# Four-column scatter bursts on GpSimd, and 192 instead of 152 columns placed by TensorE

**Profiler page.** One profiled execution on the slowest core, in us unless ns is written; L12 is line 12 of the kernel. 1 busy time (PEld: TensorE's weight loads), 2 busy tenths in 40 slices (PEclk: granted clock), 3 DMA queues, 4 the chain that ended last, 5 costly groups with the idle time before them and its releaser, 6 DMA issues. The chain is left out here.

```text
span 2846.6 us, 47492 instructions
## 1 busy us (share of the span) xinstructions
PE 2543.5 (89%) x13089; PEld 1991.0 (70%) x13089; DVE 2130.6 (75%) x4111; ACT 1684.7 (59%) x3734; POOL 1327.7 (47%) x1289
## 2 busy tenths in 40 slices
PE   7999599998799999887899998597999999977887
PEld 4588355554488999747799995366888888756676
DVE  9698599998536888653388883756999999866667
ACT  2499488882225777502377771233888888745560
POOL 1777200006404776550276776415777777710211
PEclk9999799999899999998899999798999999978999
DMA  2310000004344444323444546315888888940301
GB/s 89 83 31 2 13 0 0 0 4 149 131 176 108 143 136 128 106 72 138 130 145 143 141 107 90 106 56 180 278 278 275 278 274 280 233 98 2 106 1 44
DMA packets 127025, 338.46 MB, mean 119 GB/s; under 512 B 25511, under 2 KB 39786, under 8 KB 126894
## 3 DMA queue, kind: packets, MB, share of 16 engines
q0 software_dynamic: 61024, 172.89, 21.2%
q1 hardware_dynamic: 65870, 163.93, 17.8%
HBM read 243.04 MB, written 85.84 MB: 116 GB/s over the span
## 5 line engine op out<-in xcount | busy, mean ns | idle before, releaser
L1856 POOL DMA_INDIRECT x_got<-table_dram,src_idx x376 | 419.4, 1116 | 117.3 <-issue 90.2
L779 POOL DMA_INDIRECT feature_rows<-in_edge_attr,ids x376 | 370.2, 985 | 117.3 <-issue 110.0
L1986 DVE TENSOR_TENSOR msg<-bank,x_got 128x512 f32<-128x512 f32 x376 | 252.8, 683 | 67.9 <-PE bank L1881 48.8
L1330 DVE TENSOR_TENSOR pt_low<-bank,pt_high 128x640 fp32r<-128x640 f32 x320 | 248.7, 818 | 66.6 <-ACT pt_high L1294 65.0
L782 POOL COPY ids<-id_idx 128x136 uint32 (+2 forms) x5 | 1.2, 242 | 632.3 <-DVE id_idx L897 347.8
L730 ACT ACTIVATE hot_rest<-hot_dst,slot_w 128x128 bf16<-128x128 bf16 x864 | 272.5, 399 | 38.8 <-DVE hot_dst L690 38.8
L1294 ACT CAST pt_high<-bank 128x640 fp32r<-128x640 f32 x320 | 206.5, 697 | 100.6 <-PE bank L1247 100.6
L1324 DVE CUSTOM_DVE_ANT_0 p<-bank,log_counts 128x1254 f32<-128x1254 f32 x160 | 232.7, 1455 | 24.4 <-PE bank L1231 24.3
L1935 ACT ACTIVATE msg_high<-msg 128x512 fp32r<-128x512 f32 x329 | 206.8, 628 | 71.2 <-DVE msg L1986 71.2
L195 POOL DMA_INDIRECT slots_dram<-rec,pos x168 | 187.9, 1118 | 106.1 <-issue 105.8
L1966 DVE SCALAR_TENSOR_TENSOR msg_low<-msg,msg_high 128x512 fp32r<-128x512 f32 x329 | 223.7, 680 | 0.0
(11 more groups left out here) (415 smaller groups left out, 6668.6 us busy)
## 6 DMA issues: line engine op xcount, KB each, us to landing
features_dram<-feature_parts POOLq DMA_DIRECT2D x94, 512.0 KB
edge_got<-features_dram SPq DMA_DIRECT2D x94, 512.0 KB, 4.8
qk_dram<-qk_high SPq DMA_DIRECT2D x16, 640.0 KB, 3.0
qk_dram<-qk_low SPq DMA_DIRECT2D x16, 640.0 KB, 4.2
keys<-qk_dram SPq DMA_DIRECT2D x32, 320.0 KB, 5.0
queries<-qk_dram SPq DMA_DIRECT2D x32, 320.0 KB, 6.9
queries_low<-qk_dram SPq DMA_DIRECT2D x32, 320.0 KB, 8.6
acc_a<-zeros SPq DMA_DIRECT2D x1, 6400.0 KB
```

The lines of the kernel that those rows point to most:

```text
L779: pool.indirect_dma_start(out=rows[:, g % 2, j * ED:(j + 1) * ED], out_offset=None, in_=self.a.edge_attr_128, in_offset=bass.IndirectOffse ...
L1330: dve.tensor_tensor(p_low[:, made % 3, :, columns], unit(u).rearrange("p (j n) -> p j n", n=P), p_high[:, made % 3, :, columns].bitcast(F3 ...
L1856: pool.indirect_dma_start(out=xg[:, g % XRING, j, :], out_offset=None, in_=k.table_dram, in_offset=bass.IndirectOffsetOnAxis(ap=k.src_idx[ ...
L1986: dve.tensor_tensor(msg[:, j, :], k.bank[:, 2 + j, :], xg[:, r, j, :], ALU.add).then_inc(added_x, 1)
```

**Timings so far.**

| | before |
|---|---|
| median of 3 runs | 2856.94 us (2850.82 to 2858.29) |
| profiled execution, its time | 2848.39 us |
| profiled execution, its span | 2846.6 us |
| mean granted TensorE clock | 0.948 |
| busy: PE, DVE, ACT, POOL | 89%, 75%, 59%, 47% |
| slot table scattered and placed | about 65 to 307 us of the span |
| POOL `DMA_INDIRECT slots_dram<-rec,pos` | x168, 187.9 us busy |
| PE `MATMUL bank<-row_hot,col_part` | x760, 155.9 us busy |

**Reference program.**

```python
x = _layernorm(x + _L0_gnn_ref(x, L0_gnn_wc, L0_gnn_wn, L0_gnn_bias, edge_index), axis=-1)
x = _layernorm(x + _L1_gnn_ref(x, edge_index, ...), axis=-1)
x = _layernorm(x + _L2_gnn_ref(x, edge_index, edge_weight, L2_gnn_W, L2_gnn_b), axis=-1)
x = _layernorm(x + _L3_gnn_ref(x, edge_index, edge_attr_128, ...), axis=-1)
# in _L0_gnn_ref:
alpha = x @ wc
beta = x @ wn
sums = jax.ops.segment_sum(beta[dst], src, num_segments=x.shape[0])
```

**Modification.**

`PE_COLS` goes from 152 to 192, so that 128 columns are scattered and 192 placed. The scatters use one semaphore, and at every fourth one GpSimd waits until all before it have landed. On VectorE the last steps of the tile bookkeeping (`place3`, `blk`, `chosen`, `moves`) move behind the loop over the columns, and the sums of the dense products move ahead of them.

```diff
 BY_ACT = ((list(enumerate(PARTS_OF))[1:]), (list(enumerate(PARTS_OF))[2:]))
 ACC_BY_ACT, BY_DVE_LAST = 20, 5
-PE_COLS = 152
+PE_COLS = 192
+BURST = 4
...
     for n, c in enumerate(range(first, EC)):
-        i, u = n // 16, n // 8 % 2
-        if n % 8 == 0 and i:
-            pool.wait_ge(scattered[u], 128 * i)
+        if n and n % BURST == 0:
+            pool.wait_ge(scattered, 16 * n)
         pool.indirect_dma_start(
             out=slots_dram, out_offset=bass.IndirectOffsetOnAxis(ap=edge_pos[:, c:c + 1], axis=0),
-            in_=rec[:, c, :], in_offset=None, bounds_check=slots - 1, oob_is_err=False).then_inc(scattered[u], 16)
+            in_=rec[:, c, :], in_offset=None, bounds_check=slots - 1, oob_is_err=False).then_inc(scattered, 16)
 
...
-            for u in range(2):
-                sp.wait_ge(scattered[u], 16 * len([n for n in range(EC - PE_COLS) if n // 8 % 2 == u]))
+            sp.wait_ge(scattered, 16 * (EC - PE_COLS))
...
-            me.then(dve.scalar_tensor_tensor(key, div, float(NP), col, ALU.mult, ALU.add))
-            me.then(dve.tensor_copy(k.place3[:], key[0:1, :]))
...
-            me.then(dve.tensor_copy(k.blk[:], k.blk_f[:]))
...
+            dve.wait_ge(bias_loaded, 16)
+            with dve.Fori(0, NB // 2) as i:
+                for u in range(2):
+                    b = i * 2 + u
+                    rows = k.alpha[:, bass.ds(b, 1), :].rearrange("p b n -> p (b n)")
+                    dve.wait_ge(dense_done, b + NB + 1)
+                    dve.tensor_tensor(rows, ps_d[:, dense_bank(NB + u), :], rows, ALU.add).then_inc(alpha_summed, 1)
+                    dve.wait_ge(alpha_summed, b + 3)
+                    dve.tensor_tensor(rows, rows, bias[:], ALU.add).then_inc(alpha_added, 1)
+
+            dve.wait_ge(made, ROWS_MADE)
+            dve.wait_ge(rec_copied, 2)
+            dve.wait_ge(id_made, 2)
+            dve.wait_ge(w_low_made, 1)
+            with dve.Fori(0, rounds) as i:
+                columns(i)
+
+            me.then(dve.scalar_tensor_tensor(key, div, float(NP), col, ALU.mult, ALU.add))
+            me.then(dve.tensor_copy(k.place3[:], key[0:1, :]))
+            me.then(dve.tensor_copy(k.blk[:], k.blk_f[:]))
...
                 dve.tensor_scalar(moves[:, c, :], k.node_row[0:TP, 1:NT + 1], new_tile[0:TP, c:c + 1], None, ALU.is_equal).then_inc(moves_made, 1)
-
-            dve.wait_ge(bias_loaded, 16)
-            with dve.Fori(0, NB // 2) as i:
-                for u in range(2):
-                    b = i * 2 + u
-                    rows = k.alpha[:, bass.ds(b, 1), :].rearrange("p b n -> p (b n)")
-                    dve.wait_ge(dense_done, b + NB + 1)
-                    dve.tensor_tensor(rows, ps_d[:, dense_bank(NB + u), :], rows, ALU.add).then_inc(alpha_summed, 1)
-                    dve.wait_ge(alpha_summed, b + 3)
-                    dve.tensor_tensor(rows, rows, bias[:], ALU.add).then_inc(alpha_added, 1)
-
-            dve.wait_ge(made, ROWS_MADE)
-            dve.wait_ge(rec_copied, 2)
-            dve.wait_ge(id_made, 2)
-            dve.wait_ge(w_low_made, 1)
-            with dve.Fori(0, rounds) as i:
-                columns(i)
```

More of the change, by code:

```diff
@@ L206, in sort_edges @@
     terms_made, pos_summed, rec_copied, zeros_made, zeroed = S("terms_made"), S("pos_summed"), S("rec_copied"), S("zeros_made"), S("acc_zeroed")
-    scattered, read_back = [S(f"scattered3{u}") for u in range(2)], S("read_back3")
+    scattered, read_back = S("scattered3"), S("read_back3")
     x_loaded, wc_loaded, wn_loaded, x_transposed, xt_copied = S("x_loaded"), S("wc_loaded"), S("wn_loaded"), S("x_transposed"), S("xt_copied")
@@ L316, in _ @@
             scatter_edges(pool, PE_COLS, pos3, k.rec, k.slots3_dram, P * NT3, scattered)
-            for u in range(2):
-                pool.wait_ge(scattered[u], 16 * len([n for n in range(EC - PE_COLS) if n // 8 % 2 == u]))
+            pool.wait_ge(scattered, 16 * (EC - PE_COLS))
         @block.vector
@@ L457, in _ @@
             me.then(dve.tensor_tensor(shift1[:], shift1[:], first_tile[:], ALU.subtract))
[L459 to L470, removed]
             dve.wait_ge(bias_loaded, 16)
@@ L487, in _, with each @@
                 columns(i)
+            me.then(dve.scalar_tensor_tensor(key, div, float(NP), col, ALU.mult, ALU.add))
+            me.then(dve.tensor_copy(k.place3[:], key[0:1, :]))
+            me.then(dve.tensor_copy(k.blk[:], k.blk_f[:]))
+            def each(row):
+                return row.unsqueeze(1).to_broadcast([P, TC, NK3])
+            tile = k.tile_of[:].unsqueeze(2).to_broadcast([P, TC, NK3])
+            me.mark(dve.tensor_tensor(chosen[:], each(first_tile[:]), tile, ALU.is_le))
+            me.mark(dve.tensor_tensor(ended[:], each(tile_end[:]), tile, ALU.is_gt))
+            me.then(dve.tensor_tensor(shifted[:], each(shift1[:]), tile, ALU.add))
+            me.then(dve.tensor_tensor(chosen[:], chosen[:], ended[:], ALU.mult))
+            me.then(dve.tensor_tensor(chosen[:], chosen[:], shifted[:], ALU.mult))
+            me.then(dve.tensor_reduce(new_tile[:], chosen[:], axis=AX, op=ALU.add))
+            for c in range(TC):
+                dve.tensor_scalar(moves[:, c, :], k.node_row[0:TP, 1:NT + 1], new_tile[0:TP, c:c + 1], None, ALU.is_equal).then_inc(moves_made, 1)
             dve.wait_ge(placed, 1)
```

**After the run.** Change in run time: +0.38%.

| | before | after |
|---|---|---|
| median, 23 runs each | 2856.78 us | 2868.86 us |
| ratio to before | | 1.0038 (1.0028 to 1.0048) |
| profiled execution: time, span | 2848.39, 2846.6 us | 2865.7, 2864.0 us |
| merge of the two tables starts | 311.34 us | 323.43 us |
| first matmul of the next stage | 324.7 us | 336.9 us |

The kernel is slower by 0.38%, 0.0038 x 2856.78 = 10.9 us (8.0 to 13.7); the two medians lie 12.1 us apart. The two profiled executions lie 17.4 us apart in span, but one execution is no measure of the change: 12.1 us of the 17.4 stand at the merge and 12.7 at the gather, and the rest gathers much later, in code that the change leaves as it was.

A forecast was written before the change was run, and what follows sets the result against it. The prediction took TensorE's placement, now later than GpSimd's scatters, to end the slot-table stage: 2856.9 + 10 (later merge) - 3 (faster clock) = 2864 us, range 2852 to 2879 us.

The forecast's parts named there:

- TensorE's added time: Slot-table placement: about 1.0 us a column, 40 us for 40 more columns, part ready near 321 us instead of 281.
- The scatters end before it: GpSimd's scatters: 32 bursts of some 6.9 us, 221 us, ending near 290, perhaps 300 us, before TensorE's part.
- rival on the slow side: Scatter bursts: a landing of 3 us makes a burst 8.7 us, scatters end at 345, time about 2890 us.
- The moved VectorE operations are free: Behind VectorE's columns: about 4 us of moved operations fit in 6.16 us of idling and cost nothing.
- The clock gives 3 us back: Start of the next stage: TensorE, no longer idling for 30 us, starts at full clock, saving about 3 us.
- The feared way to the other side, columns that run 5% faster: TensorE's placement: with GpSimd disturbing less, 5% less a column, 192 columns give back 10 us, time 2854 us.
- TensorE's term: Merge of the two tables: TensorE's part now ends last, so it starts at about 321.3 instead of 311.3, 10 us later.

**Why the prediction was right, and where it was off.**

**Main cause.** Two routes fill the slot table: GpSimd's scatters and TensorE's placement. The stage ends with the later of them. TensorE's route became 42 us longer (its part was ready at 323.4 instead of 281.1 us), overtook the scatters, and now ends 12 us later than the scatters' route did. Measured: raising the placed columns from 152 to 192 and nothing else gave 2869.45 us (ratio 1.0040, 1.0024 to 1.0056), and the whole change 2868.86 us (1.0038, 1.0028 to 1.0048). With the placed columns alone at 168 the kernel took 2845.42 us (0.9959, 0.9946 to 0.9972). The merge of the two tables started at 311.3 us with 152 placed columns, at 298.5 with 168 and at 323.4 after the change, and the times follow it.

**TensorE's added time: right.** The step was 1.0 us a column, 40 us for 40 columns, the part ready at 321 us. From the first to the last matmul the placement took 320.4 - 123.9 = 196.5 us for 192 columns, against 278.5 - 123.0 = 155.5 for 152: 1.02 us a column in both, so 41.0 us more. The estimate divided by the matmuls counted in one window; the first and last starts of the line are the better source. The part was ready 42.3 us later. Of the other 1.3 us, 0.9 are a later start of the placement; it started 0.5 to 1.2 us later than in the profiled execution of before in every other kernel, also in those that had the same 152 columns, so this is that one execution's. The last 0.4 us come behind the moved VectorE operations.

**The scatters end before it: right, but with far less to spare than was thought.** The step was a burst of four scatters with one landing of 1.2 us, 6.9 us in all, and the end of the scatters near 290, perhaps 300 us. They ended at 315.5 us, the period from burst to burst being (309.8 - 66.5) / 31 = 7.85 us, with the first issue's 3 us in it. The landing itself was read rightly: in the kernel after, too, SyncE starts the read-back 316.73 - 315.54 = 1.2 us after the last scatter's end. But GpSimd goes on later than that. It stood idle for 1.92 to 1.94 us at 28 of the 31 stops, where the estimate had 1.5 (the landing, and the 0.30 of the usual gap); over 31 stops these 0.4 us make 13 us. And beside the transfers that clear the accumulators (DMA share 0.92 between 120 and 147 us), or just as they ended, three stops took 6.07, 7.43 and 5.77 us, 13 us more than the others. The Trainium skill (DMA: Bandwidth & Descriptors, section "Anatomy of one DMA") gives a DMA issued by GpSimd a fixed cost of about 2.0 us, most of it the time until the write is confirmed; the trace agrees, with 316.73 - 314.56 = 2.2 us from the start of the last scatter to the read-back that waits for it. The rows of the quiet and the busy bursts, in the kernel after:

```profile
76.23 0.97 POOL L194 DMA_INDIRECT slots_dram<-rec,pos  x1 [1.93 <-DMA slots_dram<-rec,pos]
...
128.44 1.03 POOL L194 DMA_INDIRECT slots_dram<-rec,pos  x1 [6.07 <-DMA slots_dram<-rec,pos]
...
141.50 0.99 POOL L194 DMA_INDIRECT slots_dram<-rec,pos  x1 [7.43 <-DMA slots_dram<-rec,pos]
```

This error of 15 to 25 us cost nothing, because the route had slack; only 2.4 us of it are left. The prediction's rival on the slow side, a landing of 3 us, scatters until 345 us and a time of about 2890 us, did not come, but a stop cost 73.2 / 31 = 2.36 us on average, and with 2.4 us more the scatters would have ended the stage. That this size did not matter was in part luck. With the burst waits put alone on the kernel before, where the scatters have no slack, the merge came 75 us later, and one run took 2925.94 us.

**The moved VectorE operations are free: right to within 0.4 us.** They were expected to fit in 6.16 us in which VectorE idled. With the order alone changed, that idle time was 2.91 us and the kernel took 2859.43 us (ratio 1.0005, 0.9990 to 1.0019). What they do cost is the 0.4 us by which VectorE took up TensorE's part later.

**The clock gives 3 us back: wrong.** The step took the slow start of the next stage for the mark of TensorE's 30 us of idling before the merge, and held that a TensorE that works through would start it at the full clock. Two things failed. The first is the size: the 28 matmuls were counted in a window that starts 0.7 us before the stage's first matmul; from that matmul there were 32 in 8 us, at a granted clock of 0.69. The second is the mechanism. In the kernel after, the 30 us of idling are gone, and the clock was low all the same: 29 matmuls at 0.62. And with the burst waits alone, where TensorE idled 106 us before the merge, the stage started with 38 matmuls at 0.83, faster than before. Between the merge and the next stage TensorE has little to do in every kernel, for that work is VectorE's and ScalarE's: here 5.6 us of 12.8, with 6.6 us of idling just before the first matmul, against 7.1 in the kernel before. The granted clock was 0.50 in those idle microseconds (333.5 to 336.9), stayed 0.50 until 342, and was 1.00 from 343 us. With TensorE filled with matmuls of zeros for most of that time the clock was 1.00 through the merge, yet it fell in the first matmuls behind; 36 matmuls fitted in, no more than the 38 of two kernels without a filler, and the time stayed at 2869.12 us. The Trainium skill (TensorE: Matmul & The Clock Gate, Part 1) has the same two levels, the lower one after idle time, and says that the switch does not come at a fixed point of the kernel. The 29, 32, 36 and 38 matmuls in those 8 us, each of one execution, agree with that; what part is chance and what part idle time is open.

**The sum.** 2856.9 + 10 - 3 = 2864 us was predicted, a loss of 7 us; 2868.9 was measured, a loss of 10.9 us by the ratio and 12.1 by the medians. The merge came 12.1 us later in the profiled executions, 11.2 without the 0.9 us by which that of before started its placement earlier, and the clock gave nothing. So TensorE's term was 1 to 2 us too small and the clock's 3 us did not exist: two small errors of one sign. The feared way to the other side, columns that run 5% faster when fewer scatters run beside them, did not occur: TensorE's pace stayed at 1.02 us a column.

**What to carry to other kernels.**

Where two engines share one job, write down for both the time at which their part is ready, and move work only until these times meet. Here they were 281 us for TensorE and 311 us for the scatters. A column moved adds 1.02 us to the one and takes 1.43 off the other, so they meet after about 30 / (1.02 + 1.43) = 12 columns, an estimate from these rows. Moving 16 made the kernel 12 us faster, and moving 40 made it 11 us slower. A wait for landings is free only while its route has slack; measure that slack before counting on it, and measure a stop as the issuing engine sees it, from the end of one issue to the start of the next. And no return from a faster clock should be booked while the engine still idles just before the stretch in question.

**What was not expected of the hardware.**

- A scatter issued from GpSimd cost 1.28 us in a row of others (0.98 + 0.30). Where GpSimd waited for the landing, it idled 1.93 us in place of the 0.30, and 7.43 us while other transfers ran at a DMA share of 1.01 (273 GB/s between 128.4 and 141.5 us). SyncE went on 1.2 us after the end of the last scatter, in all seven kernels (1.17 to 1.20), so GpSimd's 1.93 us are more than the landing. In the kernel before, which waits only for scatters eight and more issues old, the same traffic did not make it wait: the one gap put down to a landing is 0.3 us, the usual one.
- TensorE's clock fell although matmuls had filled the time up to 3.6 us before, and it came back at a different moment in each execution (granted clock over the next stage's first 8 us: 0.62 to 0.83). All of this moved that stage's length by 1.5 us at most (306.7 to 308.2 us).
